# The feed-forward values stay in their PSUM bank between the bias addition and the product with the gate

**Trace summary.** How to read it: one execution, slowest core, us unless ns; L and a number is a source line. 1 busy time by engine, 2 the same in 40 slices (tenths; PEclk the granted TensorE clock), 3 DMA queues, 4 the chain that set the end, 5 groups by cost and what they waited for, 6 DMA issues and landing times.

```text
span 3379.5 us, 54177 instructions
## 1 busy us (share of the span) xinstructions
PE 2812.6 (83%) x12991; PEld 1717.5 (51%) x13101; DVE 2809.4 (83%) x8061; ACT 2171.9 (64%) x4492; POOL 2593.7 (77%) x2804
## 2 busy tenths in 40 slices
PE   5777778777787877878777788969999999999997
PEld 2333333333333333333333336746767777777676
DVE  5999999999999999999999994337777777777875
ACT  4666666666666666666666663336666666666665
POOL 8888888888888888888888881038778778778773
PEclk9999999999999999999999998879999999999999
DMA  1000000000000000000000002000010101000000
GB/s 33 0 0 0 0 0 0 0 0 0 0 0 0 0 0 0 0 0 0 0 0 0 0 0 73 1 1 1 0 36 0 36 0 36 0 32 4 0 0 7
DMA packets 21860, 21.97 MB, mean 7 GB/s; under 512 B 6334, under 2 KB 19396, under 8 KB 21060
## 3 DMA queue, kind: packets, MB, share of 16 engines
q1 hardware_dynamic: 21828, 21.55, 2.0%
HBM read 21.02 MB, written 0.52 MB: 6 GB/s over the span
## 4 chain that ended last, share of the span: by engine, by line
DVE 54%; PE 21%; issue 15%; ACT 4%; POOL 3%; DVEq 2%; SPq 0%; DMA 0%; POOLq 0%; ACTq 0%
DVE bank L1017 13%; PE bank L1322 5%; DVE bank L1012 3%; DVE bank L989 3%; DVE rot_s L1235 3%; DVE sq L989 3%; DVE rot_c L1235 3%; DVE ss L1238 3%; PE bank L1564 2%; DVE qT L998 2%; PE bank L1642 2%; DVE fix_trace L1083 2%; PE bank L1426 2%; PE bank L1616 2%; DVE sq L1075 2%
## 5 line engine op out<-in xcount | busy, mean ns | idle before, releaser
L1017 DVE TENSOR_REDUCE bank<-qkv_w 128x2 f32<-128x766 f32 (+1 forms) x768 | 912.7, 1219 | 120.6 <-issue 64.9
L739 ACT COPY qkv_w<-bank 128x512 f32<-128x512 f32 x258 | 218.2, 846 | 356.9 <-PE bank L1322 356.9
L667 POOL TENSOR_TENSOR qk<-rot_c,rot_s 128x512 f32<-128x512 f32 x192 | 256.8, 1337 | 207.8 <-DVE rot_s L1235 207.8
L1322 PE MATMUL bank<-diag_h,w_part 128*128 128x512 f32 x1024 | 307.2, 421 | 118.2 <-DVE bank L1012 106.9
L585 POOL TENSOR_TENSOR diag_h<-eye,part 128x512 fp32r<-128x512 f32 x384 | 393.9, 1040 | 0.0
L578 POOL TENSOR_TENSOR qkv_w<-b,offset 128x512 f32<-128x512 f32 x258 | 269.1, 1043 | 160.4 <-ACT b L721 150.0
L1327 PE MATMUL bank<-kT,wx 128*128 128x512 f32 x516 | 277.0, 618 | 136.3 <-ACT b L721 136.3
L1322 PE MATMUL bank<-diag_x,w_part 128*128 128x512 f32 x1032 | 385.6, 495 | 0.0
L1337 PE MATMUL bank<-qT,wh 128*128 128x256 f32 (+1 forms) x768 | 254.6, 467 | 95.6 <-DVE qT L998 95.6
L674 POOL TENSOR_TENSOR rs<-rs,halfs 128x8 f32<-128x8 f32 x192 | 320.1, 1667 | 16.0
L716 ACT ACTIVATE diag_x<-eye,X 128x128 fp32r<-128x128 f32 x1036 | 327.7, 389 | 1.4 <-DVE X L1110 1.4
(11 more groups left out here) (237 smaller groups left out, 6697.5 us busy)
## 6 DMA issues: line engine op xcount, KB each, us to landing
qkv_w<-in_L_ffn_Wqkv SPq DMA_DIRECT2D x6, 1536.0 KB
o_w<-in_L_ffn_Wo SPq DMA_DIRECT2D x6, 512.0 KB
w<-in_L_ffn_W SPq DMA_DIRECT2D x6, 341.0 KB
b<-in_L_ffn_b SPq DMA_DIRECT2D x6, 341.0 KB
w<-in_L_ffn_W SPq DMA_DIRECT2D x6, 128.0 KB
x_tok<-in_x SPq DMA_DIRECT2D x1, 512.0 KB
masks<-in_masks SPq DMA_DIRECT2D x1, 512.0 KB, 3.8
out<-o_fin SPq DMA_DIRECT2D x1, 512.0 KB, 3.2
```

The costliest lines, as they stand in the source:

```text
L667: pool.tensor_tensor(o, c_, s_[:, :, ::-1, :], ALU.add).then_inc(rot_sum, 1)
L1017: return dve.tensor_reduce((sum_h, sum_x)[n][:, a:b], chain[n][:, a:b, 0:LINKS], AX_X, ALU.add)
L1322: return pe.matmul(dst, w_part[:, n, w], diag[n][:, d, a:b, :].rearrange("p n k -> p (n k)"), start=start, stop=stop or n == 0, skip_group ...
```

**Timings so far.**

- time, median of 3: 3380.21 us
- the profiled execution: 3381.28 us
- its span: 3379.5 us
- PE, PEld busy: 2812.6 us (83%), 1717.5 us (51%)
- DVE busy: 2809.4 us (83%)
- ACT busy: 2171.9 us (64%)
- POOL busy: 2593.7 us (77%)
- DMA queue q1: 2.0% of 16 engines
- chain that ended last: DVE 54%, PE 21%, issue 15%, ACT 4%, POOL 3%

**Reference program.**

```python
def ffn_layer(x, g, bln, W1, b1, W2, b2):
    mu = x.mean(-1, keepdims=True)
    var = ((x - mu) ** 2).mean(-1, keepdims=True)
    xn = (x - mu) / jnp.sqrt(var + 1e-05) * g + bln
    hg = xn @ W1 + b1
    a, gate = jnp.split(hg, 2, -1)
    return a * jax.nn.gelu(gate, approximate=False) @ W2 + b2
for i in range(DEPTH):
    x = attn_layer(shift_tokens(x), Wqkv[i], q_scale[i], k_scale[i], Wo[i]) + x
    x = ffn_layer(shift_tokens(x), ln_g[i], ln_b[i], W1[i], b1[i], W2[i], b2[i]) + x
```

**Change tried.** The bias addition writes its sum back to the bank that it reads, and the product reads it there. The tile `val` goes. TensorE's next write to bank 6, the attention output, waits for the product where it waited for the addition.

```diff
-        val = sb("val", [P, FI])
...
                     dve.wait_ge(hg_ready, count + 1)
-                    dve.tensor_tensor(val[:], bank[:, 6, 0:FI], bias[:, 0:FI], ALU.add).then_inc(val_ready, 1)
+                    dve.tensor_tensor(bank[:, 6, 0:FI], bank[:, 6, 0:FI], bias[:, 0:FI], ALU.add).then_inc(val_ready, 1)
                 if old:
                     dve.wait_ge(val_ready, i - 2)
                     dve.wait_ge(gelu_ready, i - 2)
-                    dve.tensor_tensor(hg[:], val[:], gate_g[:], ALU.mult).then_inc(mul_ready, 1)
+                    dve.tensor_tensor(hg[:], bank[:, 6, 0:FI], gate_g[:], ALU.mult).then_inc(mul_ready, 1)
...
                     if old:
-                        pe.wait_ge(val_ready, i - 2)
+                        pe.wait_ge(mul_ready, i - 2)
```

**After the run.** About level: a run takes 0.39% less time than it did.

| | before | after |
|---|---|---|
| time, median of 6 | 3382.80 us | 3368.82 us |
| lowest to highest | 3375.91 to 3388.24 us | 3367.45 to 3372.37 us |
| profiled execution, its span | 3381.28, 3379.5 us | 3368.59, 3366.8 us |
| DVE busy | 2809.4 us (83%) | 2773.7 us (82%) |
| POOL busy | 2593.7 us (77%) | 2580.4 us (77%) |

The ratio of the times is 0.9961, with a 95% interval of 0.9948 to 0.9974: faster by 0.4%, 14.0 us by the medians. (The three runs of before in front of the prediction are among the six.)

What follows compares the result with a forecast made beforehand. The prediction took two arms of the pipelined slot as ending almost together, with GpSimd's binding and shortened only by its own 0.27 us: 45 x 0.27 = 12 us, 3380 - 12 = 3368 us, 8 times in 10 between 3358 and 3373.

Steps and rivals of the forecast that it cites:

- The mutual hold-up: Product and GpSimd exclude each other over SBUF: product 1.28 us against 0.50 us, GpSimd's next instruction 1.54 against 1.28 us.
- Nothing added: Transposes ahead of the output projection already wait for the product, so TensorE's moved wait is free.
- The way to a slower end: Product stays 1.28 us; addition and product each pay some 0.15 us for one PSUM bank: 3394 us; slower, chance 0.02.
- GpSimd's arm is binding, and it sets the gain: VectorE idles 0.75 us before the normalisation until GpSimd delivers; GpSimd's arm shortens only 0.26 to 0.27 us a slot.
- The VectorE arm gains up to 0.78 us a slot: Arm through VectorE's product, TensorE's transposes and projection, to the variance: shortened by up to 0.78 us a slot.
- the other outcome that the prediction named: If GpSimd's arm has unseen slack, up to 45 x 0.78 = 35 us would go, to 3345 us.
- The sum: Over 45 slots where the product meets GpSimd's chunks: 45 x 0.27 = 12 us, 3380 - 12 = 3368 us.

**Why the prediction was right in time, and where a step was wrong.**

**The outcome and its cause.** The kernel went from 3382.8 to 3368.8 us (ratio 0.9961, 0.9948 to 0.9974). Each slot of the pipelined layers fell from 22.82 to 22.52 us, and 45 x 0.30 = 13.5 us accounts for the gain of 14.0 us (8.8 to 17.6 us). The main cause is that VectorE's product no longer has both operands in SBUF, so it and GpSimd stop holding each other up: the product takes 0.51 instead of 1.29 us, and GpSimd's next instruction 1.27 instead of 1.54 us. How much of this reached the time is set by the slower of two arms of the slot, that is, of two chains of work that both have to end before the layer norm: GpSimd's four chunks of q and k on one side, and VectorE's product, TensorE's transposes and output projection, and the variance on the other. After the change GpSimd's is the slower one.

**The mutual hold-up: right.** The prediction read the 1.28 us of the product as a wait for GpSimd's running 1.04 us multiply, since an addition of the same size with a PSUM operand took 0.50 us. With the gate's gelu in PSUM and the values left in SBUF, the product took 0.51 us, GpSimd's delay went too, and the kernel took 3369.7 us: it is the pair of SBUF operands, not the sum being kept where VectorE wrote it. The trace of before agrees on its own: in the last slots, in which GpSimd idles (17.36 us before the second line here), the product of two SBUF tiles takes 0.52 us.

```profile
3342.94 0.52 DVE L1278 TENSOR_TENSOR hg<-val,gate_g 128x341 f32<-128x341 f32 x1
```

```profile
3347.64 0.19 POOL L684 TENSOR_TENSOR rstd<-mv,eps 128x1 f32<-128x1 f32 x1 [17.36 <-DVE mv L1290]
```

The Trainium skill says it in "SBUF — State Buffer", section "SBUF: two separate sides": the port pair that VectorE and GpSimd share is an exclusive lock for the whole instruction, taken by whichever starts first, a VectorE operation with two SBUF inputs or a GpSimd operation that reads SBUF, while the other fully blocks. The product's wait agrees with it, 1.29 us beside 0.51 us. On GpSimd's side the records show 0.27 us more on the next instruction, which is less than the product's own 0.51 us; a full block for the length of the product is not shown there.

**Nothing added: right.** The addition into the bank took 0.51 us where that into SBUF took 0.50 us, and TensorE's wait that now names the product cost nothing: the projection starts 0.77 us after the product has ended. The way to a slower end, a penalty for writing and reading one bank, did not occur.

**GpSimd's arm is binding, and it sets the gain: right after the change, nearly so before it.** The prediction took the gain per slot from GpSimd's own 0.27 us, not from the product's 0.78 us. When GpSimd's arm was lengthened again with the product kept fast, the slot rose from 22.52 to 22.70 us and the time from 3368.8 to 3377.1 us. But before the change the arm through VectorE and TensorE was the last one, by a few hundredths: with GpSimd's fourth multiply done for 4 of its 8 heads and nothing else changed the slot stayed at 22.82 us, and the kernel at 3380.7 us. The prediction read the start of `rstd` 0.08 us after the variance, straight behind GpSimd's last chunk, as GpSimd being late. But 0.08 us is also what it takes where GpSimd stands waiting for the variance, as in that kernel. So GpSimd's release alone would have left the slot where it was, and the product's alone, by the estimate that follows, would have brought 0.03 us. GpSimd's arm went from an estimated 22.52 + 0.27 = 22.79 us to 22.52 us, the other from 22.82 us to 22.46 us, and the slot from the longer of the first pair to the longer of the second. The 0.30 us is that difference; the prediction's 0.27 us left out the 0.03 us between the arms.

**"The VectorE arm gains up to 0.78 us a slot": this step failed.** It gained 0.36 us (22.82 to 22.46 us), measured with GpSimd's fourth multiply halved in both kernels so that this arm alone set the slot. The prediction followed the product to the transposes and on to the output projection and did not look at what else the projection waits for. That is ScalarE's two copies of `attT`, which follow the gelu and a copy of the next unit's x in ScalarE's order. Before the change they ended 0.66 us ahead of the projection's start, so they were not seen as a wait; after it they end last and the projection, 0.76 us earlier by its transposes, starts only 0.42 us earlier. (A further 0.08 us goes in the projection, recorded with 2.05 us instead of 1.97 us, for a reason that is open.) With these copies moved ahead of the x copy (and the fourth multiply halved) the slot fell from 22.46 to 22.27 us and the time from 3361.3 to 3355.4 us. The error cost the forecast nothing, since the bound that it gives lies only 0.06 us under GpSimd's. It would have misled about the next step: the other outcome that the prediction named, 3345 us if GpSimd's arm had slack, was not to be had. Even with GpSimd's arm 0.43 us shorter the slot fell to 22.46 us and no further.

**The sum.** 45 slots x 0.27 = 12 us were forecast and 45 x 0.30 = 13.5 us came. The forecast of 3368 us stands 0.8 us from the median, and a part of that closeness is luck: it took off 12 us, where 14.0 us came, from a start of 3380.2 us, which over six runs is 3382.8 us, so the two misses nearly cancel; and runs of the same kernel before differ by 12 us (3375.9 to 3388.2).

**What to carry to other kernels.**

Where VectorE's time for one elementwise operation is far above that of its equals in size, look at where the operands lie and at what GpSimd runs beside it: one operand left in PSUM took away both engines' delays here (0.77 us and 0.27 us a slot), at no cost for the sum written there. Then don't credit the saving to the time at once. In a loop of several engines write down for each arm everything that its next step waits for, also the inputs that are ready well ahead today, since an arm gains only down to the next input; and test with one kernel that shortens the other arm which of them sets the period.

**What the runs showed of the hardware that was not expected.**

- The delay of GpSimd is smaller than the operation that it waited for: its next instruction was recorded 0.27 us longer (1.54 to 1.27 us), though the product's own work takes about 0.5 us.
- A GpSimd addition of 128x1 ahead of independent work moved the next instruction back by only 0.15 us, where the like addition in the chain of `rstd`, whose successor waits for it, took 0.27 us from start to start (2827.17 to 2827.44 us in the kernel before).
- GpSimd's multiply of 128x256 took 0.61 us beside 1.04 us for 128x512: halving its width took away 41% of its time.
- One of the last slots differs from one execution to the next by TensorE's granted clock. The kernel before was granted 0.50 of full speed (1.2 GHz of 2.4) only between 3353 and 3356 us and 0.99 from there to 3368 us; the changed one was granted 0.50 from 3336 to 3349 us. The last full slot took 18.30 us in the one and 22.22 us in the other. Before the clock fell TensorE had idled 2.28 us for ScalarE's exponential in both. The change isn't needed for it: the kernel before with the shorter GpSimd arm was granted 0.51 and took 21.99 us in the same place, and all traces but that of before have 21.8 to 22.2 us there. It costs the profiled execution of the changed kernel 3.9 us that the one of before did not pay; what the launches without a trace paid isn't known.
